# Causal mask moved from VectorE to TensorE, maxima over two PSUM banks, and norms split between VectorE and ScalarE

## The diff under test

In attention B's first pass TensorE now writes the causal mask of the diagonal block into the banks by short matmuls before the scores are added, and VectorE takes a plain maximum. Where the two banks of a head pair lie side by side, one `tensor_reduce` covers both; for that the four banks of a sequence are one PSUM tensor with a rotated start. Tile 0 of the shared bank moves so that its diagonal block stands beside that of tile 2. Both banks of a pair are now released by the same count. In every norm VectorE computes `shift = -mean * rstd` for two tiles and norms the first of them with `tensor_scalar`; ScalarE norms the second with an `Identity` activation. The strings of turns of all engines are new. GpSimd no longer builds the 128 x 512 mask.

```diff
-Q_AT = {0: 0, 2: P, 1: 0, 3: 0}
 S1_TILES = [[0, 2], [1], [3]]
+Q_AT = {0: 3 * P, 2: 0, 1: 0, 3: 0}
...
+def pair_of(L, job):
+    low = (L.start + L.at[job + (0,)]) % 4
+    if low < 3:
+        return [(0, 2, L.psum[:, low:low + 2, :])]
+    return [(r, r + 1, bank_of(L, job + (r,)).rearrange("p (a k) -> p a k", a=1)) for r in range(2)]
...
# ScalarE, ahead of the copies of the transposed tiles
+                def normed(L, label):
+                    for h in range(2):
+                        yield f"{label}{h}"
+                        act.wait_ge(s["shift"], due(L, "shift", h + 1))
+                        j = 2 * h + 1
+                        A.activation(Q.xn[:, j, :], Q.x[:, j, :], ACT.Identity, bias=Q.shift[:, j:j + 1],
+                                     scale=Q.rstd[:, j:j + 1]).then_inc(s["xna"], 1)
...
# VectorE, norm
-                        for j in range(2 * h, 2 * h + 2):
-                            V.tensor_tensor_reduce(Q.xn[:, j, :], Q.x[:, j, :], Q.mv[:, j, 0:1].broadcast_to([P, H]),
-                                                   Q.rstd[:, j:j + 1], 0.0, ALU.subtract, ALU.max,
-                                                   accum_out=Q.unused[:, j:j + 1]).then_inc(s["xn"], 1)
+                        two = slice(2 * h, 2 * h + 2)
+                        V.scalar_tensor_tensor(Q.shift[:, two], Q.mv[:, two, 0], -1.0, Q.rstd[:, two],
+                                               ALU.mult, ALU.mult).then_inc(s["shift"], 1)
+                        dve.wait_ge(s["shift"], due(L, "shift", h + 1))
+                        j = 2 * h
+                        V.tensor_scalar(Q.xn[:, j, :], Q.x[:, j, :], Q.rstd[:, j:j + 1], Q.shift[:, j:j + 1],
+                                        ALU.mult, ALU.add).then_inc(s["xn"], 1)
...
# VectorE, maxima of the first pass
-                        for r in range(2):
-                            if r and k == 0:
-                                yield f"SR{n}.{k}"
-                            head = n // 2 * NT + 2 * r + n % 2
-                            for i in S1_TILES[k]:
-                                keys = (i + 1) * P
-                                scores = bank_of(L2, ("S1", n, k, r))[:, Q_AT[i]:Q_AT[i] + keys]
-                                V.tensor_tensor_reduce(scores, scores,
-                                                       mask_qk[:, S - keys:S], 1.0, MASKED, ALU.add, ALU.max,
-                                                       Q.mxs[:, head * NT + i:head * NT + i + 1]).then_inc(s["mx"], 1)
+                        maxima = Q.mxs[:, :].rearrange("p (g r b i) -> p g r b i", g=NG, r=2, b=2)
+                        for i in S1_TILES[k]:
+                            for lo, hi, scores in pair_of(L2, ("S1", n, k)):
+                                ins = V.tensor_reduce(maxima[:, n // 2, lo:hi, n % 2, i],
+                                                      scores[:, :, Q_AT[i]:Q_AT[i] + (i + 1) * P], AX, ALU.max)
+                            ins.then_inc(s["mx"], 1)
...
# TensorE, scores of the first pass
                     into = take_both(L2, [("S1", n, k, r) for r in range(2)])
+                    end = max(Q_AT[i] + (i + 1) * P for i in S1_TILES[k])
+                    at, blocks = end - len(S1_TILES[k]) * P, len(S1_TILES[k])
+                    for first in (PARTS, 0):
+                        for r, rows in enumerate(half_rows):
+                            T.matmul(into[r][:, at:end].rearrange("p (g q) -> p g q", g=blocks)[:, :, first:first + PARTS],
+                                     mask_half[rows, PARTS - first:PARTS - first + P],
+                                     eyes[rows, PARTS:P].rearrange("p (g q) -> p g q", g=1)
+                                     .broadcast_to([PARTS, blocks, PARTS]), start=(first == PARTS), stop=False,
+                                     skip_group_check=True)
                     for i in S1_TILES[k]:
                         for r in range(2):
                             rows = slice(r * PARTS, r * PARTS + QROWS)
                             ins = T.matmul(into[r][:, Q_AT[i]:Q_AT[i] + (i + 1) * P], qst[rows, n, i * P:(i + 1) * P],
-                                           kst[rows, n, 0:(i + 1) * P], start=True, stop=True, skip_group_check=True)
+                                           kst[rows, n, 0:(i + 1) * P], start=False, stop=True, skip_group_check=True)
                     ins.then_inc(s["a"], 1)
```

More of the change, by code:

```diff
@@ L55 @@
 NMAT = 8
-NORM = dict(bn=4, mv=4, ve=2, rstd=2, xn=4, xt=2, xh=2, xl=2)
+NORM = dict(bn=4, mv=4, ve=2, rstd=2, shift=2, xn=2, xna=2, xt=2, xh=2, xl=2)
 HEADS = dict(proj=4, sq=4, sh=4, sl=4, bounced_q=64, bounced_k=64, v=2, vh=2)
@@ L65 @@
 PER2 = dict(
-    NORM, **HEADS, xs=8, t1=4, t2=4, shifts=32, landed0=64, landed1=64, a=24, mx=64, nh=4, nl=4, nm=4, mrow=128,
+    NORM, **HEADS, xs=8, t1=4, t2=4, shifts=32, landed0=64, landed1=64, a=24, mx=32, nh=4, nl=4, nm=4, mrow=128,
     s2=24, pexp=48, om=4, ev=4, tp=4, rec=4, t6=4, ot=2, oh=2, ol=2, wo=2, xres=2,
@@ L74 @@
     "pe": (
[L75 to L78, removed]
+        "110010110001010100100100101001100110000010001001101100101010000010110100111101001101001111001100"
+        "110000100110000000011111110101100101111111000111010010100010001011001001010010101011010010101100"
+        "110100001010011001100101010100111101010110001101110100101100000110011010110011011001111101101111"
+        "10011001100000011011110001110100011111111"
     ),
     "dve": (
-        "11w001100w10w1w0001w01ww001w0000111w011100w00w1011000101001100100w0100011000111w1110111101001000"
-        "000001010011w01101001000010000110011001001100111011101111101111001010111010010101000101011111011"
-        "1101110000000010010111011111010011101110"
+        "1w1011000w10ww101w0w010100ww00100111110w00w0w010101001010w11010100010001000101w11111011011001000"
+        "001w00100111110100010011010100010011011010101011101101010101100101010010101110111011011000000001"
+        "0101110111101100111100110"
     ),
     "act": (
-        "www10ww101001w0w0000100011w011000111011010100100110101001010100111100100100100011101100110101000"
-        "00011101111001100110010101010101001001101011110100100101010111011000101011001111011000001001w101"
-        "11111011000110110"
+        "w110w010www101100010w1000w000w111001101011010010010101010001010111001110001010001000011111011010"
+        "11010000101010100111111011100000100w101011000101010101100111001010010001000111011011110011111000"
+        "1100000111000111111110101"
     ),
     "pool": (
-        "w11001000w0111000001101101010101011000010000000111100111101110001111110000011001101111"
+        "w11000101010100001011010101010101100010000000011101011111110001101111000w0010110011111"
     ),
     "sync": (
-        "10wwwwwwwwww010w100010110110101"
+        "10wwwwwwwwww010w110001010110101"
     ),
@@ L213, in jobs2 @@
         if kind == "S1":
-            done = 8 * n + 2 * sum(len(tiles) for tiles in S1_TILES[:k])
-            for r in range(2):
-                done += len(S1_TILES[k])
-                jobs.append((("S1", n, k, r), "mx", done))
+            done = 4 * n + sum(len(tiles) for tiles in S1_TILES[:k + 1])
+            jobs += [(("S1", n, k, r), "mx", done) for r in range(2)]
         elif kind == "NM":
@@ L270, in build @@
         tri = sb("tri", [P, P])
-        mask_qk = sb("mask_qk", [P, S], BF16)
         mask_low = sb("mask_low", [P, P], BF16)
-        mask_half = sb("mask_half", [P, P], BF16)
+        mask_half = sb("mask_half", [P, P + PARTS], BF16)
         eyes = sb("eyes", [P, P + PARTS], BF16)
@@ L303, in build @@
         act_const = sem("act_const")
-        ONES = 20
+        ONES = 18
         GATES, MEMS, DVE_CONST, QUANT = 10, 9, 5, 7
@@ L320, in sequence @@
             Q.F2 = Stage(PERF2, [Q.L1, Q.F1, Q.L2], Q.s)
-            banks = [ctx.enter_context(nc.psum_tensor(f"bank{c}_{n}", [P, 512], F32)) for n in range(4)]
+            Q.psum = ctx.enter_context(nc.psum_tensor(f"bank{c}", [P, 4, 512], F32))
+            start = 1 + c
+            banks = [Q.psum[:, (start + n) % 4, :] for n in range(4)]
             Q.jobs = []
@@ L324, in sequence @@
                 L.at = {job: len(Q.jobs) + k for k, (job, _, _) in enumerate(jobs)}
-                L.jobs, L.banks = Q.jobs, banks
+                L.jobs, L.banks, L.psum, L.start = Q.jobs, banks, Q.psum, start
                 Q.jobs += [(L, name, count) for _, name, count in jobs]
@@ L333, in sequence @@
             Q.rstd = own("rstd", [P, NT])
-            Q.unused = own("unused", [P, NT])
+            Q.shift = own("shift", [P, NT])
             Q.xh = own("xh", [P, KH, S], F16)
@@ L535, in weights @@
                 G.memset(tri[:, :], 1.0).then_inc(pool_const, 1)
-                G.memset(mask_qk[:, :], 0.0).then_inc(pool_const, 1)
                 G.memset(mask_low[:, :], 0.0).then_inc(pool_const, 1)
@@ L539, in weights @@
                 G.memset(eyes[:, :], 0.0).then_inc(pool_const, 1)
```

(36 more changed lines are left out.)

## What the kernel has to compute

```python
def _layernorm(x, axis=-1, eps=1e-05):
    m = jnp.mean(x, axis=axis, keepdims=True)
    v = jnp.var(x, axis=axis, keepdims=True)
    return (x - m) / jnp.sqrt(v + eps)

def _L0_attn_b_ref(in_features, W_Q, W_K, W_V, W_O):
    ...
    scores = jnp.einsum('bhqd,bhkd->bhqk', q, k) * scale
    causal = jnp.tril(jnp.ones((S, S), dtype=bool))
    scores = jnp.where(causal[None, None], scores, -jnp.inf)
    attn = jax.nn.softmax(scores, axis=-1)
    out = jnp.einsum('bhqk,bhkd->bhqd', attn, v)
    ...

x = L0_attn_a_hidden_states                          # (16, 512, 256)
x = x + _L0_attn_a_ref(_layernorm(x, axis=-1), ...)
x = x + _L0_ffn_ref(_layernorm(x, axis=-1), ...)
x = x + _L0_attn_b_ref(_layernorm(x, axis=-1), ...)  # 16 heads of 16
x = x + _L0_ffn_ref(_layernorm(x, axis=-1), ...)
```

## Where the time went without the edit

| | before |
|---|---|
| time, median of 3 runs | 287.2 us (286.77 to 287.69) |
| profiled execution, time | 287.86 us |
| profiled execution, span of the slowest core (core 6) | 286.1 us |
| spans of the 8 cores | 282.7 to 286.1 us |
| TensorE busy | 234.8 us (82%) |
| VectorE busy | 203.5 us (71%) |
| ScalarE busy | 178.2 us (62%) |
| GpSimd busy | 132.6 us (46%) |
| chain that ended last | TensorE 38%, VectorE 22%, ScalarE 16%, GpSimd 9%, DMA 8% |

### Its profile

One profiled execution on the slowest core, in us unless ns is written; L12 is line 12 of the kernel. 1 busy time (PEld: TensorE's weight loads), 2 busy tenths in 40 slices (PEclk: granted clock), 3 DMA queues, 4 the chain that ended last, 5 costly groups with the idle time before them and its releaser, 6 DMA issues.

```text
span 286.1 us, 6743 instructions; the slowest of 8 cores (282.7 to 286.1 us)
## 1 busy us (share of the span) xinstructions
PE 234.8 (82%) x2562; PEld 143.6 (50%) x2562; DVE 203.5 (71%) x650; ACT 178.2 (62%) x359; POOL 132.6 (46%) x156
## 2 busy tenths in 40 slices
PE   0599677999877989698968656696998999799994
PEld 0435556778765567334822331233434446465684
DVE  3875968976898769833799989988948124977231
ACT  2279998999634850487424651357639985367940
POOL 7304667999767786669825800000000000637520
PEclk9999997999997999979988985559589999999999
DMA  6793655640000000001570486000000000000013
GB/s 171 232 291 125 185 202 190 192 143 2 2 3 8 0 2 0 0 0 57 150 226 14 128 206 112 3 1 5 1 3 4 3 3 0 2 0 1 3 37 110
DMA packets 14968, 20.17 MB, mean 71 GB/s; under 512 B 2072, under 2 KB 12632, under 8 KB 14936
## 3 DMA queue, kind: packets, MB, share of 16 engines
q1 hardware_dynamic: 13848, 18.70, 22.6%
q10 hardware_dynamic: 1088, 1.05, 1.1%
HBM read 13.32 MB, written 6.29 MB: 69 GB/s over the span
## 4 chain that ended last, share of the span: by engine, by line
PE 38%; DVE 22%; ACT 16%; POOL 9%; DMA 8%; issue 4%; SPq 1%; ACTq 0%; POOLq 0%; DVEq 0%
DVE bank L1088 9%; PE bank L1232 7%; PE bank L1338 7%; POOL place L626 7%; PE bank L1215 4%; PE bank L1174 4%; DMA kst<-wall 3%; DMA kst<-by_dim 3%; PE bank L1308 3%; PE bank L1191 3%; ACT place L705 2%; PE bank L1325 2%; ACT place L703 2%; DVE place L947 2%; PE bank L1296 2%
## 5 line engine op out<-in xcount | busy, mean ns | idle before, releaser
L1088 DVE CUSTOM_DVE_ANT_0 bank<-bank,mask_qk 128x384 f32<-128x384 f32 (+3 forms) x128 | 58.4, 520 | 9.4 <-PE bank L1308 9.1
L812 ACT ACTIVATE place<-bank 128x512 f32<-128x512 f32 (+1 forms) x96 | 43.0, 535 | 20.9 <-PE bank L1325 20.4
L565 POOL TENSOR_TENSOR ve<-mv,epsc 128x2 f32<-128x2 f32 x16 | 3.6, 223 | 87.5 <-DVE mv L941 87.5
L626 POOL TENSOR_TENSOR place<-place 128x512 f16<-128x512 f32 x32 | 37.6, 1201 | 5.9 <-ACT place L764 5.8
L587 POOL TENSOR_TENSOR place<-place 128x512 f16<-128x512 f32 x22 | 27.7, 1267 | 14.3 <-ACT place L705 14.1
L1232 PE MATMUL bank<-w2q,place 128*128 128x256 f16 x256 | 29.5, 273 | 2.2 <-DVE place L976 1.1
L1308 PE MATMUL bank<-kst,qst 48*128 48x128 f16 (+3 forms) x128 | 20.6, 381 | 12.3 <-DVE mxs L1088 7.4
L703 ACT ACTIVATE place<-bank,b1c 128x512 f32<-128x512 f32 x32 | 22.4, 701 | 9.9 <-PE bank L1215 7.2
L1232 PEld LDWEIGHTS bank<-w2q,place 128*128 128x128 f16 x256 | 24.7, 98 | 7.3 <-DVE place L976 2.0
L1161 PE MATMUL bank<-ident,place 128*128 128x128 f32 x64 | 12.4, 330 | 13.6 <-DVE unused L947 13.6
L1338 PE MATMUL bank<-place,vb 128*32 128x512 f32 (+3 forms) x256 | 22.6, 488 | 0.0
(11 more groups left out here) (155 smaller groups left out, 536.6 us busy)
## 6 DMA issues: line engine op xcount, KB each, us to landing
by_row<-place SPq DMA_DIRECT2D x16, 128.0 KB, 3.9
qst<-by_row SPq DMA_DIRECT2D x4, 512.0 KB, 4.5
kst<-by_row SPq DMA_DIRECT2D x8, 256.0 KB, 4.6
by_dim<-place SPq DMA_DIRECT2D x8, 256.0 KB, 3.1
qst<-by_dim SPq DMA_DIRECT2D x8, 192.0 KB, 3.7
kst<-by_dim SPq DMA_DIRECT2D x8, 192.0 KB, 4.6
x<-x SPq DMA_DIRECT2D x4, 256.0 KB, 4.8
f_stage<-w1t SPq DMA_DIRECT2D x1, 1024.0 KB, 10.2
```

The source lines that it names most:

```text
L626: G.tensor_tensor(Q.alp[:, n % 2, k, :], am[:, k, :], Q.ahp[:, n % 2, k, :], ALU.subtract).then_inc(s["al"], 1)
L812: A.activation(Q.pf[2 * (n % PAIR_SLOTS) + r][:, S2_COL[k]:S2_COL[k] + S2_W[k]], bank_of(L2, ("S2", n, k, r))[:, 0:S2_W[k]], ACT.Exp, scal ...
L1088: V.tensor_tensor_reduce(scores, scores, mask_qk[:, S - keys:S], 1.0, MASKED, ALU.add, ALU.max, Q.mxs[:, head * NT + i:head * NT + i + 1]) ...
```

## A guess before measuring

The prediction took the second attention to alternate between VectorE and TensorE, so VectorE savings count in full only in its first part. About -5.5 + 3 - 1.5 = -4 us gave 283.2 us, range 277.5 to 289.

## Timing with the edit

Faster: a run takes 3.5% less time than it did.

| | before | after |
|---|---|---|
| time, median of 4 runs | 287.15 us (286.77 to 287.69) | 277.56 us (276.11 to 280.48) |
| ratio to before | | 0.9648 (0.9607 to 0.9689) |
| profiled execution, time and span | 287.86, 286.1 us | 277.51, 275.8 us |
| VectorE busy | 203.5 us | 185.5 us |
| TensorE busy, instructions | 234.8 us, 2562 | 233.3 us, 2754 |

What follows compares the result with a forecast made beforehand.

Steps and rivals of the forecast that it cites:

- -5.5 (maxima): Second attention: the plain maxima without masked add and accumulator read take about 5 to 6 us off the path.
- + 3 (masks): Second attention: 192 added short mask matmuls, 12 us of TensorE time, put perhaps 3 us on the path.
- - 1.5 (norms): Norms: a tiny shift and one VectorE call, ScalarE doing the other tile, take 1 to 2 us off the path.
- The higher clock: Second attention, VectorE part: mask matmuls fill TensorE's idle time and may even hold its clock up; no size given.
- The saving on VectorE: Maxima of the second attention: 0.18 us saved on each of four widths, 16 head pairs, 11.5 us of VectorE time.
- Roughly half of it lies where VectorE sets the pace: Second attention: of 11.5 us saved on VectorE about 5 to 6 us come off the path.
- In the TensorE part perhaps a quarter, 3 us, lands on the path: Second attention, where TensorE is busiest: of 12 us of added mask matmuls 3 us lengthen the path.
- 1 to 2 us net: Norms: some 0.4 us saved on VectorE for each of 16 halves, part taken back by handover and ScalarE's queue.
- The handover to ScalarE: Norms: the extra handover between engines, with ScalarE's own queue, takes back part of the saving, leaving 1 to 2 us.
- The other side: Score stage set by TensorE at its low clock: all 12 us of masks land, about 292 us; slower had 0.21.

## Looking back

### Why the prediction had the direction right and the size wrong

It forecast 283.2 us, 4 us off, from a sum of -5.5 (maxima) + 3 (masks) - 1.5 (norms). The kernel took 277.56 us, 9.6 us off. Added one after the other, by ratios, the parts measured +2.3 us (new turns), -7.9 (masks and maxima together) and -4.5 (shared norms). So the step that failed most is the net of maxima and masks: -2.5 us in the sum, about -8 in the runs.

**The main cause.** In the first pass of attention B VectorE sets the pace: its maxima went from 59.8 to 49.5 us of busy time, and with the new turns and norms in both kernels that took the pass from 73.1 to 65.8 us and the time by 2.8% (8 us). VectorE's busy time in the pass fell by 10.1 us there and its idle time rose by 2.7, so the gain is time that VectorE no longer works, not time that it no longer waits. It needs the new order of turns: with the old one the same shorter maxima left the time at 0.9977 of before (0.9933 to 1.0021), because VectorE's idle time in the pass rose from 9.2 to 16.0 us. The new turns alone made the kernel 0.8% slower (290.29 us). So neither is the gain by itself; the two together are.

**What stays open.** With the masks on TensorE its clock in the pass was 0.88 instead of 0.77. In the changed kernel the cores with a clock of 0.89 to 0.92 left VectorE idle for 8.5 to 9.0 us, those with 0.85 to 0.87 for 9.3 to 11.2 us. The higher clock, which the prediction had named as possible, may thus have kept some 2 us of waiting away; no run isolates it. Nor was the common release of both banks tried by itself.

**The saving on VectorE: right in its total, in part by luck.** The prediction worked out 11.5 us for the maxima, 0.18 for each pair of blocks, from an existing reduce of 2,048 elements. Measured: 10.2 us, 0.16 for each pair. The call over 1,024 elements took 1220 ns where 1.14 us were estimated, so the widest pair saved 0.10 us; halving the longer call had halved its fixed part too, and the narrower blocks made up for it. With one call for each bank instead, VectorE's maxima took 53.0 us: pairing the banks brought 3.5 us, dropping the mask add and its accumulator read the other 6.7.

**"Roughly half of it lies where VectorE sets the pace": wrong.** The pass shortened by 9.1 us (norms on VectorE alone) and by 7.3 us (norms shared) when masks and maxima were exchanged under the new turns, 70 to 90% of the 10.2 us. The rows had been read as two parts, one with VectorE busy and one with TensorE busy at 18.59 of 20 us. For the old order that second part was read fairly: from 200.4 to 215.3 us the chain of the kernel before runs through TensorE and ScalarE, for example

```profile
202.06 0.16 PE bank L1296 x4
202.22 0.44 PE bank L1325 x2
202.69 1.09 ACT place L812 x2
...
206.94 3.86 PE bank L1338 x32
```

But the division belongs to the old order of turns and its clock, and was carried over to a kernel in which both are new. With the old order not even half arrived: the pass became 2.0 us shorter.

**"In the TensorE part perhaps a quarter, 3 us, lands on the path": too much.** The mask matmuls hold 1.7 us of the chain from 140 to 215 us. With them made twice the pass took 66.2 us, against 65.8 with them once, and the whole 0.973 of before against 0.9648, intervals overlapping. Their 12 us of TensorE time were estimated well (13.6 measured), but the engine was busy for 233.3 us in all, 1.5 us less than before, with 192 more instructions: the other matmuls took less time.

**"1 to 2 us net" for the norms: too small.** With norms on VectorE alone the changed kernel took 282.15 us (0.9806 of before, against 0.9648): the norms are worth 4.5 us. VectorE's share of them fell from 23.1 to 13.7 us, 0.6 us for each half norm where 0.4 had been estimated; against the kernel before, whose calls took 644 ns and not 762, it is 0.33. The first score matmul started 5.0 us earlier and the part after the first pass was 2.0 us shorter. The handover to ScalarE was feared to eat most of the saving; about half of it arrived.

**The turns were left out of the sum.** They had been named as new and given no term. Alone they cost 2.3 us: the first pass began 3.1 us later and was 1.8 us shorter. With the shorter maxima they let the saving through, and this is worth far more than their own cost.

**The other side did not come.** The feared case was a first pass set by TensorE at its low clock, 292 us. In the stretch from 160 to 180 us, where the clock was lowest (0.57), the chain was VectorE call after call, and it was so too with the masks made twice, at a clock of 0.83.

### What to carry to other kernels

Split a stage into the time in which the engine under suspicion is busy and the time in which it waits, before and after: here the busy time in the pass fell by 9 to 10 us with either order of turns, and the waits decided how much of it arrived. When work is taken off an engine whose program order is fixed, look at what the others do in the time that comes free: without a new order of turns the saving came back as waiting. Doubling a suspected cost bounds it in one run, if the trace confirms that the dose was doubled too: here twice the mask matmuls were only 3.3 us more of busy time. Of the 9.4 us that the shared norms took off VectorE about half came off the time.

### What was not expected of the hardware

More matmuls made TensorE no busier. Going from 192 to 384 mask matmuls raised their group from 13.6 to 16.9 us only, and TensorE's total went from 233.3 to 232.9 us; the granted clock of the stretch from 160 to 180 us, a mix of the levels of 1.2 and 2.4 GHz, was 0.83 with the extra matmuls and 0.57 without (0.77 and 0.63 in the mean of the cores). That is one profiled execution of each, so the clock's part in it is not proven.

What the plain maximum saves does not grow with the width. For 512, 384, 256 and 128 scores of one bank the masked add with maximum took 716, 594, 454 and 317 ns on average, and the plain maximum in one call for each bank 680, 545, 412 and 280: 36 to 49 ns less, at a slope of 1.04 ns an element in both. The accumulator read adds 0.06 us in the chain. Each call that was spared by pairing the banks saved about 60 ns more, as the 58 additional calls showed. By the Trainium skill, page "VectorE: DVE Perf Modes", the perf-mode tier table, `tensor_reduce` runs at one element a cycle whatever its type and place. The slope of 1.05 ns an element over two banks agrees.
